# Another layout of the SBUF arena and another order around the last tiles of the rotary attention

### Which function is being tuned?

```python
x = x + _L1_xattn_ref(_layernorm(x), ctx_1024, ctx_1024, ...)
x = x + _L1_attn_ref(_layernorm(x), L1_attn_Wq, L1_attn_Wk, L1_attn_Wv, L1_attn_Wo)
x = x + _L1_ffn_ref(_layernorm(x), L1_ffn_W_experts, L1_ffn_b_experts, L1_ffn_W_router, L1_ffn_b_router)

def _L1_attn_ref(x, Wq, Wk, Wv, Wo):          # 16 heads of 32
    q, k, v = ...                             # x @ W.T, split in heads
    q, k = _rope(q, sin, cos), _rope(k, sin, cos)
    scores = einsum('bhqd,bhkd->bhqk', q, k) / sqrt(512)
    scores = scores + slopes * rel            # the distance bias (alibi)
    return einsum('bhqk,bhkd->bhqd', softmax(scores), v) @ Wo.T

def _L1_ffn_ref(x, W_experts, b_experts, W_router, b_router):
    router_weights = softmax(x @ W_router.T + b_router)   # the 2 best of 8 kept
    expert_out = einsum('bsd,eod->bseo', x, W_experts) + b_experts
    return einsum('bseo,bse->bso', expert_out, router_weights)
```

### Which lines change?

Seven things move. (1) The arena: Wv of the rotary attention goes from offset 0 to 24576, a region that the cross-attention's output weights hold until its end; the rope tables, the bias `alibi`, the normalised rows `xn2` and the router's tables go to the low part. (2) In SyncE's queue the load of Wv goes from ahead of the end of the cross-attention to behind it, behind nine small tables, and the load of Wo goes with it. (3) The wait ahead of the loads of Wq and Wk is on a product made, no longer on that product taken. (4) On TensorE the output projection of tile 6 stands ahead of the turning of the queries and keys of tile 7 and not behind tile 7's scores. (5) The output projection of tile 7 goes behind the logits of tile 6, and the turning of tile 7's rows into the experts' part. (6) On VectorE the softmax's first part of tile 7 goes behind the additions of tile 6 and the places of tile 4, and its second part behind the normalisation of tile 6; the additions and the normalisation of tile 7 go further back. (7) ScalarE takes tile 6's rows ahead of the last output.

```diff
--- before.py
+++ after.py
@@ -147,8 +147,8 @@
         wk1, wv1, qp, ut = carve(arena, 0, W, W, KD * H * P, KD * H * P)
         wo1, wq1, bo1 = carve(arena, 24576, W, W, D)
         W1 = KD * D
-        awv1, rope, xn2 = carve(arena, 0, W1, 4 * D, TILES * D)
-        awo1, awq1, awk1 = carve(arena, 26624, W1, W1, W1)
+        rope, alibi = carve(arena, 0, 4 * D, H * S)
+        awv1, awo1, awq1, awk1 = carve(arena, 24576, W1, W1, W1, W1)
         (wexp1,) = carve(arena, 2 * W, EXPERTS1 * W1)
 
         xn, xnT = carve(work, 0, D, D)
@@ -179,15 +179,14 @@
         ctxT, ctxr, plast = [ctxT0, ctxT1], [ctxr0, ctxr1], [plast0, plast1]
         oT1 = qT1
 
-        (alibi,) = carve(work, 2 * D, H * S)
-        (xn2T, router1, brouter, iota8, ebase, blockno, blockrow, tri1, ones1, bexp, eqk) = carve(
-            arena, 24576, D, KD * EXPERTS1, EXPERTS1, EXPERTS1, EXPERTS1, BLOCKS1 * EXPERTS1, BLOCKS1, P // 2, P // 2, D,
+        (xn2, xn2T, router1, brouter, iota8, ebase, blockno, blockrow, tri1, ones1, bexp, eqk) = carve(
+            arena, 2560, TILES * D, D, KD * EXPERTS1, EXPERTS1, EXPERTS1, EXPERTS1, BLOCKS1 * EXPERTS1, BLOCKS1, P // 2, P // 2, D,
             TILES * TOPK1 * EXPERTS1)
         (xgk0, xgk1, xgk2, xgk3, xgkT0, xgkT1, yk0, yk1, yk2, wmat) = carve(
             work, 9480, D, D, D, D, D, D, D, D, D, TILES * S)
         (share,) = carve(arena, 0, TILES * TOPK1 * EXPERTS1)
         xgk, xgkT, yk, wT = [xgk0, xgk1, xgk2, xgk3], [xgkT0, xgkT1], [yk0, yk1, yk2], xn[:, 0:TILES * S]
-        yg = list(carve(arena, 0, *[D] * (SPARSE * TOPK1)))
+        yg = list(carve(arena, 24576, *[D] * (SPARSE * TOPK1)))
         (zeros,) = carve(work, 13900, D)
         tri1, ones1 = tri1.bitcast(BF16), ones1.bitcast(BF16)
 
@@ -529,8 +528,7 @@
                     taken = c.proj.value()
                     values()
                     project("v")
-                    if i + 2 < TILES:
-                        project_out()
+                    project_out()
                     turned = rest_keys(taken)
                     if i >= 2:
                         positions_in_experts(pe, c)
@@ -541,21 +539,18 @@
                     if i + 2 < TILES:
                         turn_xn()
                     scores(turned)
-                    if i + 2 == TILES:
-                        project_out()
                     if i >= 1:
                         choice_logits(pe, c, rows)
+                rows = turn_rows(pe, c, TILES - 2)
                 values()
-                project_out()
-                rows = turn_rows(pe, c, TILES - 2)
                 positions_in_experts(pe, c)
                 choice_logits(pe, c, rows)
-                rows = turn_rows(pe, c, TILES - 1)
+                project_out()
                 positions_in_experts(pe, c)
-                return rows
 
             if st.rope:
-                return rotary()
+                rotary()
+                return
             if not entered:
                 turn_xn()
                 queries_keys(True)
@@ -792,7 +787,7 @@
                 tile(False)
             tile(True)
 
-        def moe1_pe(pe, c, turned):
+        def moe1_pe(pe, c):
             def count_chosen(to):
                 return nc.tensor.matmul(to[:, 0:EXPERTS1], ones1, cumb1, start=True, stop=True)
 
@@ -829,6 +824,7 @@
             c.sel1.add()
             wait(pe, s_sel1, c.sel1.value())
             pe_project(pe, c, count_chosen)
+            turned = turn_rows(pe, c, TILES - 1)
             choice_logits(pe, c, turned)
             pe.wait_ge(s_w["experts1"], 16 * EXPERTS1)
             for e in range(FIRST1):
@@ -1181,14 +1177,11 @@
                         normalise_rows(dve, i - 1)
                     if places:
                         choose_experts(dve, c, i - 2)
-                    if not ahead:
-                        take_places(dve, c, i - 2)
-                        shift_scores()
                     for half_ in range(2):
                         add_to_x(i, half_)
                     if ahead:
                         layernorm_measured(dve, i + 2)
-                    if places and ahead:
+                    if places:
                         take_places(dve, c, i - 2)
                 step_(0, False, False)
                 dve.wait_ge(s_w["tables1"], 16 * TABLES1)
@@ -1196,17 +1189,18 @@
                 with rounds(dve, TILES - 4, [(c.proj, st.per_proj), (c.s, st.rows), (c.e, 1), (c.route, 1)]) as i:
                     step_(i + 2)
                 step_(TILES - 2, ahead=False)
+                shift_scores()
                 take_choice_logits(dve, c)
+                normalise_rows(dve, TILES - 2)
                 turn_probs()
-                normalise_rows(dve, TILES - 2)
                 choose_experts(dve, c, TILES - 3)
-                for half_ in range(2):
-                    add_to_x(TILES - 1, half_)
-                normalise_rows(dve, TILES - 1)
                 take_places(dve, c, TILES - 3)
                 take_choice_logits(dve, c)
                 choose_experts(dve, c, TILES - 2)
+                for half_ in range(2):
+                    add_to_x(TILES - 1, half_)
                 take_places(dve, c, TILES - 2)
+                normalise_rows(dve, TILES - 1)
 
             if st.rope:
                 rotary()
@@ -1647,8 +1641,8 @@
                 step_(ahead=False)
                 exps()
                 choice_exp()
+                take_rows()
                 take_out()
-                take_rows()
                 choice_exp()
 
             if st.rope:
@@ -1773,8 +1767,8 @@
             route_pe(pe, c)
             experts_pe(pe, c)
             cross_pe(pe, c)
-            rows = attention_pe(pe, attn1, c)
-            moe1_pe(pe, c, rows)
+            attention_pe(pe, attn1, c)
+            moe1_pe(pe, c)
 
         @block.vector
         def _(dve):
@@ -1996,14 +1990,12 @@
                 clear(i)
                 load_ctx(3, i)
 
-            sp.wait_ge(s_proj_free, before + (TILES - 1) * CROSS_TILE - 2)
+            sp.wait_ge(s_proj, before + (TILES - 1) * CROSS_TILE - 2)
             load(awq1, "aq1", KD, s_w["aq1"])
             load(awk1, "ak1", KD, s_w["ak1"])
-            load(awv1, "av1", KD, s_w["av1"])
             sp.dma_start(rope, t["rope"]).then_inc(s_w["rope"], 16)
             sp.dma_start(alibi, t["alibi"]).then_inc(s_w["alibi"], 16)
             sp.wait_ge(s_end["xattn1"], 1)
-            load(awo1, "ao1", KD, s_w["ao1"])
             load(router1, "router1", KD, s_w["tables1"])
             load_row(brouter, "brouter1", s_w["tables1"])
             load_row(iota8, "iota8", s_w["tables1"])
@@ -2013,6 +2005,8 @@
             sp.dma_start(tri1, t["tri"]).then_inc(s_w["tables1"], 16)
             sp.dma_start(ones1, t["ones"]).then_inc(s_w["tables1"], 16)
             sp.dma_start(bexp, t["bexp1"]).then_inc(s_w["tables1"], 16)
+            load(awv1, "av1", KD, s_w["av1"])
+            load(awo1, "ao1", KD, s_w["ao1"])
             for e in range(EXPERTS1):
                 sp.dma_start(wexp1[:, e * W1:(e + 1) * W1], t["experts1"][e * P:(e + 1) * P, :]).then_inc(s_w["experts1"], 16)
             sp.wait_ge(s_table, 1)
```

### What does the profiler show before the change?

One profiled execution on the slowest core, in us unless ns is written; L12 is line 12 of the kernel. 1 busy time (PEld: TensorE's weight loads), 2 busy tenths in 40 slices (PEclk: granted clock), 3 DMA queues, 4 the chain that ended last, 5 costly groups with the idle time before them and its releaser, 6 DMA issues. The chain is left out here.

```text
span 2308.7 us, 48152 instructions
## 1 busy us (share of the span) xinstructions
PE 2183.6 (95%) x19151; PEld 1640.5 (71%) x19151; DVE 1070.8 (46%) x2908; ACT 346.7 (15%) x807; POOL 249.5 (11%) x298
## 2 busy tenths in 40 slices
PE   7999999999689999999977999999999999999798
PEld 6788888888578888888855676676666766555443
DVE  4665335444534444444424445454454544465623
ACT  0000011111011111111101212122212212121110
POOL 0000000000034333344320000000000000001102
PEclk9999999999799999999998999999999999998799
DMA  7234420000269999999984321311203213400134
GB/s 267 89 97 151 112 89 11 18 9 19 101 209 330 329 328 332 332 334 326 328 274 143 105 87 36 105 66 48 92 31 105 86 37 146 173 11 29 44 126 151
DMA packets 84432, 329.23 MB, mean 143 GB/s; under 512 B 11039, under 2 KB 11807, under 8 KB 74992
## 3 DMA queue, kind: packets, MB, share of 16 engines
q1 hardware_dynamic: 65456, 284.15, 34.5%
q0 software_dynamic: 16576, 39.50, 6.9%
q10 hardware_dynamic: 2304, 4.20, 0.5%
HBM read 278.04 MB, written 51.18 MB: 143 GB/s over the span
## 5 line engine op out<-in xcount | busy, mean ns | idle before, releaser
L627 PEld LDWEIGHTS psum<-work,arena 128*128 128x128 f32 x3072 | 354.4, 193 | 31.7 <-issue 30.8
L627 PE MATMUL psum<-work,arena 128*128 128x128 f32 x3072 | 355.0, 276 | 1.4 <-ACT work L1692 1.4
L391 PEld LDWEIGHTS psum<-work,arena 128*128 128x128 f32 x2560 | 292.6, 194 | 8.6 <-issue 8.2
L391 PE MATMUL psum<-work,arena 128*128 128x128 f32 x2560 | 294.0, 277 | 3.4 <-DMA arena<-in_q 2.2
L1813 POOL TENSOR_TENSOR small<-small 128x1 f32<-128x1 f32 x136 | 72.1, 530 | 1997.3 <-issue 892.9
L702 PE MATMUL psum<-work,arena 128*128 128x257 f32 x1024 | 234.0, 382 | 0.8 <-DVE arena L1358 0.8
L1567 ACT COPY work<-psum 128x512 f32<-128x512 f32 (+1 forms) x214 | 112.8, 553 | 791.1 <-PE psum L302 711.8
L725 PE MATMUL psum<-work 128*128 128x512 f32 x512 | 225.7, 594 | 6.0 <-ACT work L1567 5.3
L397 PE MATMUL psum<-arena,work 128*128 128x512 f32 x448 | 209.8, 622 | 2.8 <-issue 2.2
L702 PEld LDWEIGHTS psum<-work,arena 128*128 128x128 f32 x1024 | 190.7, 191 | 28.1 <-issue 1.2
L635 PE MATMUL psum<-arena,work 128*128 128x512 f32 x384 | 180.3, 605 | 2.0 <-DVE work L1309 2.0
(11 more groups left out here) (211 smaller groups left out, 2182.0 us busy)
## 6 DMA issues: line engine op xcount, KB each, us to landing
arena<-in_experts SPq DMA_DIRECT2D x64, 2304.0 KB, 9.7
expert_rows<-work SPq DMA_DIRECT2D x8, 2304.0 KB, 9.1
work<-in_ctxT SPq DMA_DIRECT2D x32, 514.0 KB, 4.1
work<-in_ctx SPq DMA_DIRECT2D x32, 512.0 KB, 3.7
work<-in_ctx_tail SPq DMA_DIRECT2D x32, 450.0 KB, 3.4
arena<-in_experts SPq DMA_DIRECT2D x8, 1024.0 KB, 15.3
arena<-in_qkv SPq DMA_DIRECT2D x1, 6144.0 KB, 19.1
work<-expert_rows SPq DMA_DIRECT2D x21, 256.0 KB, 2.7
```

Source lines behind the costliest of these rows:

```text
L391: done = nc.tensor.matmul(to[:, n * P:(n + 1) * P], w[:, j, at:at + P], src[:, j * P:(j + 1) * P], start=(j == 0), stop=(j == KD - 1))
L627: done = nc.tensor.matmul(to[:, n * P:(n + 1) * P], w[:, at:at + P], xgT[e % 2][:, j * P:(j + 1) * P], start=(j == 0), stop=(j == KD - 1))
```

### How long did it take before?

| what | before |
|---|---|
| median of 3 runs | 2313.44 us (2310.49 to 2318.77) |
| the profiled execution, its own time and its span | 2310.49 us, 2308.7 us |
| busy: PE, PEld, DVE, ACT, POOL | 95%, 71%, 46%, 15%, 11% |
| chain that ended last, PE's share in it | 43%; the next are DVE, issue, DMA, ACT with 1% each |
| granted TensorE clock, mean | 0.972 |
| granted clock at 1975 to 2055 us | 1.00 |
| queries, keys and two products of one tile: start to start at full clock | 2011.89 to 2032.18 us |
| the same in the slower stretch | 2083 to 2109.76 us |
| PE idle in 1992 to 2010 us, while the experts' 8 MB come in | 3.75 of 18 us |

### What happened to the run time?

New time over old: 1.0061, so slower.

The kernel after takes 2327.41 us (median of 5, 2324.36 to 2330.42) against 2312.78 us before: 1.0061 of before, 95% interval 1.0042 to 1.0080, so +14.1 us (9.7 to 18.5). In a second set of runs the kernel after took 2325.25 us (median of 10) against 2313.91 us: 1.0044, interval 1.0028 to 1.0059, +10.2 us (6.5 to 13.7). It is slower.

The account below looks back on a forecast made before the run. TensorE was taken to bound the kernel where the change acts, so its new waits count: +7.3 us at the start and +3.5 us at the end, +10.8 us in sum, gave 2324 us, range 2314 to 2331.

Parts of the forecast that it names:

- a stall at the start of the rotary attention: Before tile 0's values, TensorE stands 7.3 us for Wv, issued late behind nine small tables and landing at about 1990.1.
- a longer end: Around tiles 6 and 7, reordered projection and normalisations delay the values product, logits and first whole expert: +3.5 us, an estimate.
- the delay of 3 us: At the end, tile 6's normalisation inside the softmax makes the values product start some 3 us later, at 2169.
- The other half of the step: At the end, tile 7's normalisation behind the last places holds up its logits and the first whole expert, partly given back.
- The way to end not slower: Late stretch: new idle time keeps the clock up for four slow steps, some 20 us back, 2304 us; chance of faster 0.07.
- The steps of the tiles between: The steady steps between the start and end of the rotary attention are untouched by the change.
- the earlier release of the loads of Wq and Wk: In the load queue, releasing these loads earlier gains nothing, as both are in place long before.
- Wo cost nothing: At the start of the rotary attention, Wo lands a few us after Wv, which the stall hides.

### Why was the prediction right, and the two steps that missed?

The prediction was 2324 us, slower by 10.8 us, as the sum of a stall at the start of the rotary attention (+7.3) and a longer end (+3.5). The kernel took 2327.4 us in one set of runs (+14.1 us against before, 9.7 to 18.5) and 2325.3 us in another (+10.2, 6.5 to 13.7). Direction, main cause and total held; two terms were mis-sized, in opposite directions, the start by 5.5 to 6 us too low and the end by some 2.5 us too high. So it is in part luck that the total came so near.

**The main cause is the late load of Wv.** The new layout puts Wv where the cross-attention's output weights are read to the end, so its load can only be issued then, and the queue gives it out behind nine small tables. TensorE needs Wv some 7 us after its first query product and waited 8.0 and 8.6 us for it in two executions. With the layout and the loads of the change alone, all orders of work as before, the kernel took 2322.4 us against 2311.3, +11.3 us (7.9 to 15.0). That is most of the loss. The stall was forecast at 7.3 us from the time the queue was released, the time of the last table's issue and the 5.4 us that a load of the same size took there. It came out longer because the load took 6.3 and 6.9 us in these two executions. With Wv moved to the head of the queue the wait was 2.9 us and the kernel took 2318.1 us, so 5 us of the stall were the place in the queue, and the rest was the wait for the region to come free.

**Missed: the lower clock behind the stall.** The prediction counted the idle time alone. But TensorE's granted clock, 1.00 until the stall, was 0.58 in the 7 us behind it, and the 8 matmuls of the values took 6.5 us where they had taken 3.4; a second dip to 0.72 made the values of tile 1 take 5.4 us and not 3.7. Together 4.7 us, so the start cost 12.8 and 13.3 us in two executions and not 7.3. The trace before showed full clock there and only shows the lower one further on, and the prediction used the clock only as a way to win. The first dip is bound to the stall and not to layout or queue: with one wait added to the kernel before, and nothing else changed, a stall of 8.05 us was followed by a values product of 6.7 us at 0.58, and the kernel took 2319.4 us, +8.1 (5.1 to 11.1). Loads beside the matmuls don't do it alone either: before the change, ten products took 4.45 us at full clock beside a load at 426 GB/s. The Trainium skill, page "TensorE: Matmul & The Clock Gate", section "Part 1: The HAM clock gate", says that TensorE drops to 1.2 GHz after idling and that activity releases it to 2.4 GHz. By that rule the matmuls right behind the stall run at half speed, and the rows agree: 6.5 us against 3.4. The second dip came in the kernel after and in that with the layout and loads alone, each time behind a gap of 1.6 to 1.7 us in which TensorE waited for nothing that the profile shows; gaps of 1.4 and 1.5 us at the same place (before, and with the orders alone) were not followed by one, and neither were gaps of 1.8 to 2.2 us some 7 us earlier, while one of 2.4 us there, with Wv at the head of the queue, was (ten products in 6.15 us and not 4.45). What makes these gaps, and which of them lowers the clock, is open.

**Missed: the end, forecast at +3.5 us.** The step said that the output projection, moved ahead of the scores, would no longer cover the softmax of the last tile, and that a normalisation put into that softmax would delay the values product by 3 us. With the orders of the change alone, layout and loads as before, the kernel took 2311.1 us against 2311.3; the ratio 1.0008 (0.9996 to 1.0019) is +1.8 us (-0.9 to +4.4), which does not rule 3.5 out by itself. The traces narrow it: from the values product of tile 6 to the first whole expert the new order took 41.9 us against 40.8 at the same clock of 0.72, and 39.6 against 38.8 at about 0.8. So about 1 us; the time in which TensorE stood still in that part grew by 1.2 us in the mean over three executions with the old order and four with the new. From the values product of tile 6 to that of tile 7 it took 23.3 us and the old order 23.1, both at that 0.72; the delay of 3 us did not come. The reason can be read in the timeline before: VectorE could not start turning the weights until the logits of tile 5 were in, which stood behind the projection on TensorE (scores shifted by 2159.4 us, logits at 2163.0). The normalisation of 3.7 us filled a hole of that size. Three rows of VectorE in the kernel before (start us, us; the shifted scores, the logits, the softmax's second part):

```profile
2158.72 0.69 DVE L1079 TENSOR_TENSOR work<-work,small 128x512 f32<-128x512 f32 x1
...
2163.02 0.17 DVE L962 TENSOR_TENSOR small<-psum,arena 128x8 f32<-128x8 f32 x1 [0.37 <-PE psum L356]
...
2163.36 0.68 DVE L1086 TENSOR_REDUCE small<-work 128x16 f32<-128x512 f32 x1
```

From the end of the shifted scores to the softmax's second part (L1086) are 3.95 us there. With the orders of the change alone they are 4.00 us, with the normalisation in between. A wait of 3.1 us for the turned weights became one of 1.5. The other half of the step came true: with these orders alone TensorE waited 5.5 and 4.7 us for the normalised rows of the last two tiles, where it had waited 2.2 us for those of the last, and in return two waits of 4.3 us in all for the choice of experts were gone.

**The way to end not slower, the clock kept up by the new idle time and 20 us given back.** A gain of that size came in one execution, but whether through the new idle time isn't shown: the kernel after once took 2307.5 us, with a granted clock of 0.97 from tile 2 to tile 6 where it was 0.91 in the other, and the part from tile 2 to the first whole expert took 156.6 us and not 172.4. It came in none of the 20 other executions on record (2318.4 to 2333.6 us), so it was rightly held unlikely. What decides over the clock in that stretch isn't known: over the executions profiled otherwise the part took 168.8 to 172.4 us, whatever the order at the end.

**Steps that held.** The steps of the tiles between were not changed, and the earlier release of the loads of Wq and Wk gained nothing: TensorE waited 0.7 us ahead of its first query product as before, for a copy by ScalarE and not for a load, and queries and keys took 7.13 us. Wo cost nothing either: it landed 9.1 us after its issue at 1989.8 us, and its first product ran at 2023 us.

### What carries over to other kernels?

A weight buffer's place decides when its load may start: before giving it a region, look up who reads that region last, and compare that time plus the measured landing with the first use. In a stretch bound by TensorE, a stall can cost more than its length: here a wait of 8 us cost 11 by the end of the product behind it, as that product ran at the lower clock. An operation put ahead of a chain costs nothing if the chain had a hole of that size, so look for what that engine itself was waiting for before adding the operation's time.

### What did the runs show of the hardware?

- A stall of 8 us in a dense run of matmuls was followed by a granted clock of 0.55 to 0.58 over the next 7 to 8 us, where it had been 1.00; one of 2.9 us was followed by a values product of 5.4 us and not 3.4.
- Ten matmuls of 128x512 in f32 took 4.45 us at a clock of 1.00 while 426 GB/s of weights came in beside them.
- The same kernel on the same inputs took 2307.5 and 2329.4 us in two executions. 15.8 us of the difference lie in one stretch of some 160 us, where the clock was higher in the first.
- The same 1 MB load took 5.6 us from issue to landing at the head of its queue, and 6.2 to 6.9 us behind nine small ones (three executions).
